# Hybrid block on Trainium2: the state-space part cut in eight chunks, the second feed-forward moved up behind the first

**Profiler page.** One profiled execution on the slowest core, in us unless ns is written; L12 is line 12 of the kernel. 1 busy time (PEld: TensorE's weight loads), 2 busy tenths in 40 slices (PEclk: granted clock), 3 DMA queues, 4 the chain that ended last, 5 costly groups with the idle time before them and its releaser, 6 DMA issues.

```text
span 480.0 us, 8756 instructions; the slowest of 8 cores (473.7 to 480.0 us)
## 1 busy us (share of the span) xinstructions
PE 370.4 (77%) x3089; PEld 241.0 (50%) x3089; DVE 381.3 (79%) x715; ACT 277.2 (58%) x602; POOL 201.4 (42%) x282
## 2 busy tenths in 40 slices
PE   0646696777775667999988879686589699999966
PEld 0333272363554534666645645353255456666643
DVE  2177959979896798999998897784599898999861
ACT  2031151351625867888879755866766966775541
POOL 2083303723202355687767443432333432653320
PEclk9955977975987789999999979659889989999997
DMA  7650000000000000000000000000000000000000
GB/s 204 100 167 2 1 1 1 1 1 2 1 3 0 0 1 2 1 2 1 0 2 3 0 1 1 1 1 0 1 1 2 22 1 23 25 23 23 23 23 23
DMA packets 9614, 8.31 MB, mean 17 GB/s; under 512 B 1873, under 2 KB 9314, under 8 KB 9570
## 3 DMA queue, kind: packets, MB, share of 16 engines
q1 hardware_dynamic: 9570, 7.74, 6.2%
HBM read 5.64 MB, written 2.10 MB: 16 GB/s over the span
## 4 chain that ended last, share of the span: by engine, by line
PE 26%; ACT 10%; issue 8%; DVE 3%; POOL 3%; POOLq 0%; ACTq 0%; DVEq 0%
PE banks L1196 13%; PE banks L1243 8%; ACT f_xT L1297 2%; PE banks L1256 1%; ACT L1389 1%; POOL f_t L1134 1%; PE banks L1179 1%; ACT L1326 1%; PE banks L1190 1%; PE banks L1281 1%; DVE f_s_conv L1567 1%; ACT f_unused L1332 1%; PE banks L1182 1%; ACT f_silu L1326 1%; ACT w_rows L1391 1%
## 5 line engine op out<-in xcount | busy, mean ns | idle before, releaser
L1134 POOL TENSOR_TENSOR f_t<-f_t,f_inverse 128x960 f32<-128x960 f32 (+2 forms) x38 | 60.5, 1592 | 89.5 <-DVE f_inverse L1556 89.4
L1196 PE MATMUL banks<-gateT,f_xT 128*128 128x192 f16 (+1 forms) x384 | 72.7, 339 | 30.7 <-ACT f_xT L1297 30.7
L1196 PE MATMUL banks<-upT,f_xT 128*128 128x512 f16 (+1 forms) x384 | 68.1, 317 | 0.0
L1196 PEld LDWEIGHTS banks<-gateT,f_xT 128*128 128x128 f16 x384 | 35.6, 104 | 59.9 <-ACT f_xT L1297 36.2
L1526 DVE SCALAR_TENSOR_TENSOR f_total<-f_magic,f_t 128x960 f32<-128x960 f32 (+2 forms) x38 | 39.3, 1034 | 24.2 <-ACT f_magic L1307 23.9
L1196 PEld LDWEIGHTS banks<-upT,f_xT 128*128 128x128 f16 x384 | 33.7, 100 | 17.2 <-issue 0.2
L1499 DVE TENSOR_REDUCE f_scale<-f_t 128x60 f32<-128x960 f32 (+2 forms) x38 | 37.6, 990 | 4.8 <-ACT f_t L1338 1.9
L1541 DVE SCALAR_TENSOR_TENSOR f_on_grid<-f_magic,f_total 128x960 f16<-128x960 f32 (+2 forms) x38 | 38.0, 999 | 0.6
L1307 ACT ACTIVATE f_magic<-f_t 128x960 f32<-128x960 f32 (+2 forms) x38 | 33.2, 873 | 1.8 <-POOL f_t L1134 1.4
L1179 PE MATMUL banks<-ident,f_parts 128*128 128x128 f16 x320 | 29.6, 225 | 5.5 <-ACT f_hT L1302 2.9
L1491 DVE SCALAR_TENSOR_TENSOR f_t<-banks,units,f_silu 128x704 f32<-128x704 f32 x32 | 28.1, 877 | 7.1 <-ACT f_silu L1326 7.0
(11 more groups left out here) (191 smaller groups left out, 897.3 us busy)
## 6 DMA issues: line engine op xcount, KB each, us to landing
x_res<-L_attn_a_x SPq DMA_DIRECT2D x4, 512.0 KB, 7.5
out<-x_res SPq DMA_DIRECT2D x8, 256.0 KB, 2.1
w_rows<-L_ffn_w_down SPq DMA_DIRECT2D x1, 704.0 KB, 16.7
w_rows<-L_ffn_w_gate SPq DMA_DIRECT2D x1, 640.0 KB, 7.4
w_rows<-L_ffn_w_up SPq DMA_DIRECT2D x1, 640.0 KB, 15.3
w_qkg<-L_attn_a_Wq SPq DMA_DIRECT2D x1, 128.0 KB, 4.0
w_qkg<-L_attn_a_Wk SPq DMA_DIRECT2D x1, 128.0 KB, 4.0
w_qkg<-L_attn_a_Wg SPq DMA_DIRECT2D x1, 128.0 KB, 3.9
```

The source lines that it names most:

```text
L1134: nc.gpsimd.tensor_tensor(t, t, broadcast(inverse[:, blocks].unsqueeze(2), [P, count, QBLOCK]), ALU.mult).then_inc(t_ready, 1)
L1196: last = nc.tensor.matmul(out[:, first:end], xT[:, n % 2, c], w[:, side, wc, first:end], start=j == 0, stop=j == len(passes) - 1)
```

**Starting point.**

- median of 3 runs: 481.93 us (480.99 to 483.3)
- the profiled execution, its time: 481.79 us
- its span (slowest core): 480.0 us
- spans of the eight cores: 473.7 to 480.0 us
- busy, share of the span: PE 77%, DVE 79%, ACT 58%, POOL 42%

**Reference program.**

```python
x = x + attn_a(_layernorm(x), ...)                 # gated linear attention
x = x + ffn(_layernorm(x), w_gate, w_up, w_down)   # first feed-forward
x = x + attn_b(_layernorm(x), ...)                 # state-space part
x = x + ffn(_layernorm(x), w_gate, w_up, w_down)   # second feed-forward, same weights

def ffn(x, ...):            # inter = 704, every operand quantized in blocks of 16
    h = silu(fp4_linear(x, w_gate)) * fp4_linear(x, w_up)
    return fp4_linear(h, w_down)

def attn_b(x, ...):         # N = 16 states
    xc = depthwise_conv(x, conv_w, taps=4, padding=1) + conv_b
    proj = xc @ Win + b_in
    delta, B_in, C = proj[..., :16], pair_means(proj[..., 16:48]), pair_means(proj[..., 48:])
    A = -exp(A_log); dA = softplus(delta) * A; A_bar = exp(dA)
    B_bar = where(abs(A) < 1e-4, 1 + dA/2 + dA*dA/6, (A_bar - 1) / A) * B_in
    h[t] = A_bar[t] * h[t-1] + B_bar[t]            # scan along the tokens
    return C * h @ Wout + b_out
```

**Change tried.** The state-space part takes chunks of 256 tokens, eight instead of four. A chunk needs the first tile of the next one for its last taps. Its steps are now: first tap on ACT two steps ahead of START, tap 1 on DVE one step ahead, taps 2 and 3 and the projection in START, logarithms and `soft` in START + 1, decays and the whole scan in START + 2, the addition of the pair in START + 3 and ahead of the scale of that step's quantization. `soft` moves from the step behind the logarithms to the end of their own step. A START comes every second step, from 10 to 24. GAP = 3 goes, so the second feed-forward's first tile is in step 16, and the pipeline has 38 steps behind the three that fill it in place of 41. In ACT's order the row sums of the last layer come ahead of the logarithms.

```diff
-    GAP = 3
-    turns = 2 * tiles + GAP
+    turns = 2 * tiles
...
-    HALF = seq // 2
-    per_half = HALF // P
+    CHUNK = 2 * P
+    per_chunk = CHUNK // P
+    CHUNKS = seq // CHUNK
...
-    START = [tile + Y_BEHIND + 2 + later for tile, later in zip(last_tile, (0, 1, 0, 1))]
-
+    START = [per_chunk * (u + 1) + Y_BEHIND + 2 for u in range(sequences * CHUNKS)]
+
+    FIRST_TAP_STEP = [step - 2 for step in START]
+    NEAR_TAP_STEP = [step - 1 for step in START]
     PROJECT_STEP = START
-    TAP_STEP = [step - 1 for step in PROJECT_STEP]
-    LOG_STEP = [step + 1 for step in PROJECT_STEP]
-    SOFT_STEP = [step + 1 for step in LOG_STEP]
-    SCAN_STEP = [step + 1 for step in SOFT_STEP]
-    PAIRS = per_half // 2
-    PAIR_STEP = [step + 1 + i for step in SCAN_STEP for i in range(PAIRS)]
+    LOG_STEP = [step + 1 for step in START]
+    SCAN_STEP = [step + 2 for step in START]
+    PAIR_STEP = [step + 3 for step in START]
...
-            state_space_logarithms(k)
             if k + 3 >= tiles:
                 row_sums(k + 3)
+            state_space_logarithms(k)
...
         def state_space_decays(k):
-            if k in SOFT_STEP:
-                u = SOFT_STEP.index(k)
+            if k in SCAN_STEP:
+                u = SCAN_STEP.index(k)
                 act.wait_ge(soft_ready, u + 1)
...
-            if k in SOFT_STEP:
-                u = SOFT_STEP.index(k)
-                dve.wait_ge(log_ready, u + 1)
-                if u == 0:
-                    dve.wait_ge(s_bias_step, BIAS_STEPS)
-                nc.vector.scalar_tensor_tensor(soft, s_ps[DELTA], b_neg[:], soft, ALU.max, ALU.add).then_inc(soft_ready, 1)
+            if k in PAIR_STEP:
+                j = PAIR_STEP.index(k)
+                dve.wait_ge(pair_done, j + 1)
+                pair = x_res[:, per_chunk * j:per_chunk * (j + 1), :]
+                nc.vector.tensor_tensor(pair, pair, pair_ps, ALU.add).then_inc(pair_added, 1)
...
-            fold_taps(k)
+            near_taps(k)
+            far_taps(k)
             scan(k)
...
+        def near_taps(k):
+            if k in NEAR_TAP_STEP:
+                u = NEAR_TAP_STEP.index(k)
+                dve.wait_ge(tap_ready, DC * (u + 1))
+                fold(u, (1,))
+
+        def far_taps(k):
             if k in PROJECT_STEP:
                 u = PROJECT_STEP.index(k)
...
+                dve.wait_ge(s_normT_ready, last_tile(u) + 1)
+                fold(u, (2, 3))
...
-            scale_inputs(k)
+            soften(k)
```

More of the change, by code:

```diff
@@ L957, in feed_forwards_and_state_space, with last_tile @@
     sequences = tiles // per_seq
-    HALF = seq // 2
-    per_half = HALF // P
+    CHUNK = 2 * P
+    per_chunk = CHUNK // P
+    CHUNKS = seq // CHUNK
     FLAT = 1e-4
     DELTA, B_ROWS, C_ROWS = (slice(kind * QUADRANT, kind * QUADRANT + N) for kind in range(3))
-    last_tile = [s * per_seq + (per_half if h == 0 else per_seq - 1) for s in range(sequences) for h in range(2)]
-    START = [tile + Y_BEHIND + 2 + later for tile, later in zip(last_tile, (0, 1, 0, 1))]
-    PROJECT_STEP = START
-    TAP_STEP = [step - 1 for step in PROJECT_STEP]
-    LOG_STEP = [step + 1 for step in PROJECT_STEP]
-    SOFT_STEP = [step + 1 for step in LOG_STEP]
-    SCAN_STEP = [step + 1 for step in SOFT_STEP]
-    PAIRS = per_half // 2
-    PAIR_STEP = [step + 1 + i for step in SCAN_STEP for i in range(PAIRS)]
+    def last_tile(u):
+        return per_chunk * (u + 1) if u % CHUNKS < CHUNKS - 1 else per_chunk * (u + 1) - 1
+    START = [per_chunk * (u + 1) + Y_BEHIND + 2 for u in range(sequences * CHUNKS)]
+    FIRST_TAP_STEP = [step - 2 for step in START]
+    NEAR_TAP_STEP = [step - 1 for step in START]
+    PROJECT_STEP = START
+    LOG_STEP = [step + 1 for step in START]
+    SCAN_STEP = [step + 2 for step in START]
+    PAIR_STEP = [step + 3 for step in START]
     def sb(what, shape, dtype=F32):
@@ L1011, in feed_forwards_and_state_space @@
     s_normT = sb("s_normT", [P, sequences, DC, LEFT + seq + RIGHT])
[L1013 to L1017, removed]
+    s_conv = sb("s_conv", [P, CHUNKS, DC, CHUNK])
+    soft, decay, taylor, b_bar = (before.quantizer.w[0:N, i * CHUNK:(i + 1) * CHUNK] for i in range(4))
+    state = before.quantizer.w[0:N, 4 * CHUNK:6 * CHUNK].rearrange("n (h l) -> n h l", h=2)
+    gated = sb("gated", [N + 1, CHUNK])
     a, flat, a_neg, a_inv, a_flat, not_flat = (sb(w, [N, 1]) for w in ("a", "flat", "a_neg", "a_inv", "a_flat", "not_flat"))
@@ L1020, in feed_forwards_and_state_space @@
     b_neg, decay_bias = sb("b_neg", [N, 1]), sb("decay_bias", [N, 1])
-    s_ps, pair_ps = banks[0:rows, 3], banks[:, 4].rearrange("p (t d) -> p t d", t=2)
+    s_ps, pair_ps = banks[0:rows, 3, 0:CHUNK], banks[:, 4].rearrange("p (t d) -> p t d", t=2)
     sum_ready, mean_ready, squares_ready, var_ready, root_ready, shift_ready, norm_ready = (
@@ L1055, in live @@
     def live(n):
-        return 0 <= n < tiles or tiles + GAP <= n < turns
+        return 0 <= n < turns
     def through(n):
-        return max(0, min(n + 1, tiles)) + max(0, min(n + 1, turns) - tiles - GAP)
+        return max(0, min(n + 1, turns))
     def slot_live(k):
@@ L1075, in tile_of @@
     def tile_of(n):
-        return n if n < tiles else n - tiles - GAP
+        return n % tiles
     def x_tile(i):
@@ L1103, in heads_before, with chunk_cols @@
         return max(0, min(k - Y_BEHIND - 1, tiles))
-    def half_cols(u):
-        return HALF - (u % 2)
+    def chunk_cols(u):
+        return CHUNK - (u % CHUNKS == CHUNKS - 1)
     def sync(sp):
@@ L1121, in gpsimd @@
         nc.gpsimd.memset(s_normT[:, :, :, LEFT + seq:], 0.0).then_inc(s_cleared, 1)
-        nc.gpsimd.memset(s_conv[:, 1, :, HALF - 1:], 0.0).then_inc(s_cleared, 1)
+        nc.gpsimd.memset(s_conv[:, CHUNKS - 1, :, CHUNK - 1:], 0.0).then_inc(s_cleared, 1)
         nc.gpsimd.memset(gated[:], 1.0).then_inc(s_cleared, 1)
@@ L1251, in state_space_pair @@
                 j = PAIR_STEP.index(k)
-                pe.wait_ge(gated_ready, j // PAIRS + 1)
+                pe.wait_ge(gated_ready, j + 1)
                 wait_some(pe, pair_added, j)
-                for t in range(2):
-                    first = ((j % PAIRS) * 2 + t) * P
-                    last = nc.tensor.matmul(pair_ps[:, t], gated[:, first:first + P], ssm.w_out[:],
+                for t in range(per_chunk):
+                    last = nc.tensor.matmul(pair_ps[:, t], gated[:, t * P:(t + 1) * P], ssm.w_out[:],
                                             start=True, stop=True)
@@ L1280, in state_space_project @@
                 for c in range(DC):
-                    last = nc.tensor.matmul(s_ps, ssm.w_mean[:, c], s_conv[:, u % 2, c],
+                    last = nc.tensor.matmul(s_ps, ssm.w_mean[:, c], s_conv[:, u % CHUNKS, c],
                                             start=c == 0, stop=c == DC - 1)
@@ L1406, in first_tap @@
         def first_tap(k):
[L1407 to L1412, removed]
+            if k in FIRST_TAP_STEP:
+                u = FIRST_TAP_STEP.index(k)
+                s, h, cols = u // CHUNKS, u % CHUNKS, chunk_cols(u)
+                act.wait_ge(s_normT_ready, per_chunk * (u + 1))
+                wait_some(act, projected, u + 1 - CHUNKS)
                 for c in range(DC):
-                    nc.scalar.activation(s_conv[:, h, c, 0:cols], s_normT[:, s, c, h * HALF:h * HALF + cols], ACT.Identity,
+                    nc.scalar.activation(s_conv[:, h, c, 0:cols], s_normT[:, s, c, h * CHUNK:h * CHUNK + cols], ACT.Identity,
                                          scale=ssm.tap[:, c, 0:1], bias=ssm.conv_b[:, c:c + 1]).then_inc(tap_ready, 1)
@@ L1532, in feed_forward @@
                 nc.vector.bn_aggr(s_mv[:, i % 2], s_bn[:]).then_inc(s_stats, 1)
[L1533 to L1537, removed]
             if late:
@@ L1556, in feed_forward, with fold, soften @@
                 nc.vector.reciprocal(inverse[:, s], scale[:, p, s]).then_inc(inverse_ready, 1)
-        def fold_taps(k):
+        def fold(u, taps):
+            s, h, cols = u // CHUNKS, u % CHUNKS, chunk_cols(u)
+            for tap in taps:
+                for c in range(DC):
+                    wait_some(dve, conv_step, FOLDS * u + (tap - 2) * DC + c + 1)
+                    sums = s_conv[:, h, c, 0:cols]
+                    nc.vector.scalar_tensor_tensor(sums, s_normT[:, s, c, h * CHUNK + tap:h * CHUNK + tap + cols],
+                                                   ssm.tap[:, c, tap:tap + 1], sums, ALU.mult, ALU.add).then_inc(conv_step, 1)
+        def near_taps(k):
[4 more added lines that the diff above has]
+        def far_taps(k):
             if k in PROJECT_STEP:
                 u = PROJECT_STEP.index(k)
[L1561 to L1574, removed]
+                dve.wait_ge(s_normT_ready, last_tile(u) + 1)
+                fold(u, (2, 3))
+        def soften(k):
+            if k in LOG_STEP:
+                u = LOG_STEP.index(k)
+                dve.wait_ge(log_ready, u + 1)
+                if u == 0:
```

(8 more changed lines are left out.)

**Forecast.** DVE was taken as the bound: some 193.5 us of work at near 7% idle makes the stretch from step 10 208 to 210 us, 10 to 12 us less, the rest unchanged; forecast 471.5 us, range 465 to 478.

**Outcome.** New time over old: 1.0438, so slower.

The changed kernel takes 502.54 us (median of 4 runs, 502.04 to 505.34) against 481.87 us for the kernel before in the same job: a ratio of 1.0438, 95% interval 1.0391 to 1.0485. It is slower by 20.7 us. The profiled execution, the 505.34 one, has a span of 503.5 us on its slowest core; the eight cores lie between 494.2 and 503.5 us.

The account below looks back on a forecast made before the run.

Parts of the forecast that it names:

- What sets the pace: Behind attention, DVE sets the pace wherever slots are full: busy 49.36 of 54 us from 224 to 278.
- DVE's work: From step 10 to the last full slot, DVE's busy time goes from about 187 us to some 193.5 us.
- The idle share: Step 10 to last full slot: DVE idle near 7%, under the full stretches' 9%, as chunk work fills its waits.
- The other way to the end: Chunk work makes ACT late for DVE, both waiting in order: idle 15%, stretch 228 us, kernel about 489 us; slower 0.06.
- The table loads: On ACT, eight more loads of 1.28 us, about 10 us, fit its idle time on average.
- The empty steps: Stretches from 278 to 355 us hold 20 us of idle DVE time; six partial slots become three full ones.

**Why the prediction was wrong.**

The prediction was 471.5 us with a range of 465 to 478; the kernel takes 502.5 us, 4.4% slower than before.

- **What sets the pace.** The prediction took DVE as the pace of every full step, from windows of the kernel before in which DVE was busy 49.36 of 54 us. In the changed kernel a ring through ACT, DVE, POOL and PE, each waiting for the one before, takes 23.9 us for two steps in which DVE has 19.6 us of work, and earlier pairs take 26.6 us. With DVE's waits for ACT's logarithms and decays cut, two steps took 19.8 us: there DVE is the pace.
- **DVE's work.** The estimate was 193.5 us from step 10 to the last full slot: twice as many of the convolution's taps and of the scan's instructions, each half as long, less what the merged slots save. Measured: 193.05 us. This term was right.
- **The idle share: the step that failed.** The prediction said 7%, "because chunk work now fills the place where DVE waited for POOL and ACT". Some of that did happen: the waits ahead of `total`, an instruction of DVE's rounding in every step, fell from 23.9 to 10.1 us. But the idle share came out at 20% (47 of 240 us; the kernel before had 15%, 33 of 220 us), because the same edit put two new waits of DVE for ACT into every chunk: 24.4 us for the logarithms at the end of their step and 13.3 us for the decays in the middle of the next, 3.6 us for both together before. Neither was priced. With both cut, DVE was idle for 11.5 of 210 us, 5.5%: the forecast share fits a kernel without them. The change's own lines show where they come from: ACT's logarithm, `soft` (the one DVE instruction that turns the logarithm into the input of the decays), ACT's decays and DVE's scan each had a step between them and the next, or at least half of one, and now the last three follow each other across engines within one step and its neighbour's end.
- **The main cause** is the shortened chain between ACT and DVE: `soft`, decays and scan of a chunk now follow each other so closely that they close a ring, and DVE stands idle in every chunk. Runs show it. With DVE's part of the chain reading a constant buffer in place of ACT's results, ACT's decays not waiting for `soft`, and every instruction kept, the kernel took 466.6 us, 36.0 us less. With only the decays' link to the scan cut it took 478.6 us, 24.0 us less. With only `soft`, and so the wait for the logarithms, moved from the end of its step into the next it took 503.0 us, no less: the lost time reappeared as a wait for the decays ahead of the scan, 33.4 us of it.
- **The other way to the end.** The prediction's rival, each engine waiting in order for the other, was half of the right mechanism. It was priced at 489 us, from an idle share of 15%, and any slower outcome got a chance of 6%. But it put the reason in ACT's load (table loads, decays and taps in every pair of steps). ACT's load wasn't it: in the run that kept all of ACT's work and cut only the waits, DVE was busy for 198.5 of 210 us. Its average load (174 of 240 us) said nothing, since a ring leaves each engine idle in turn.
- **The table loads.** They were taken to fit ACT's idle time. Of the load ahead of silu that is right: with Identity in place of Silu, and so without that load, the kernel took 503.8 us. The one ahead of the logarithms stands on the ring in the timeline; no run removed it. The Trainium skill, "ScalarE: Activation LUTs", section "What ACT_TABLE_LOAD costs", puts a switch at 1283 ns for the load and 1380 ns for a drain. The trace here agrees with the first number and shows no second: the instruction ahead of the load ends at 344.01 us (start 343.81, 0.20 us long), the load runs from 344.02 to 345.30, and the exponential behind it starts at 345.31.
- **The empty steps.** They were said to hold 20 us of idle DVE time, of which the merging would keep 10 to 12. With the three steps put back, the changed kernel took 505.7 us, so their removal is worth some 3.2 us as the kernel now stands, hardly more than the noise. Nor did all 20 us lie in the half-filled steps: those ran from about 284 to 338 us, where DVE was idle for 15.2 us. That a removed step gives back so little because a ring sets the length of those that remain is argued from the timeline, and no run tests it alone.

The loss can be followed from run to run. The shorter chain in the kernel before, halves and empty steps kept: 491.2 us, 9.6 us more than the 481.6 us of that job. From there to eight chunks of 256 with the short chain and the empty steps (505.7 us): 14.5 us more. This step changes more than one thing: the chunks' length, the place of the taps and of the pair's addition in DVE's order, and the place of the row sums in ACT's. That the ring turns eight times in place of four is the likely reason, but none of these was run alone. Without the empty steps (502.5): 3.2 us less. That eight chunks with the longer chain would be faster than before wasn't tried: the scan of a chunk would then come behind the projection of the next, and both use the same PSUM buffer.

The clock adds to it. In the pairs from 257.7 to 311 us, which take 26.6 us each, TensorE's granted clock is 0.79; in the next, of 23.93 us, it is 0.86; from step 10 to the last full slot it is 0.86, against 0.91 in the kernel before and 0.98 with both waits cut. Six matmuls of the gate projection take 2.74 us behind PE's waits of 1.64 and 0.83 us, at a granted clock of 0.50 (the lower level, 1.2 GHz), and 1.47 us later in the same ring, at 1.00 (2.4 GHz): the lower level costs that turn 1.3 us there. How much of the 20.7 us is due to the clock alone no run here separates.

**What to carry to other kernels.**

In a software pipeline across engines that each run their instructions in program order, count for each chain how many times it crosses engines within one step, and place the consumer where its producer's own program order has already passed; the timelines of before give both times. An engine's busy share, even 91%, is a pace only as long as no chain closes within its period: a stage less in the chain can cost more over all turns than the steps it saves at the ends (here 9.6 us with four chunks already, against some 3.2 us for three steps). The largest wait in a list need not be on the ring: take it away alone and see whether it comes back elsewhere.

**What the runs showed of the hardware.**

- The size of a wait did not tell what it cost. Moving DVE's larger wait for ACT, the 24.4 us for the logarithms, changed 502.5 into 503.0 us; cutting the smaller, the 13.3 us for the decays, gave 478.6 us. With the smaller gone, cutting the larger as well, and with it ACT's wait for DVE's result, gave another 12.0 us.
- The granted clock of TensorE was 0.86 from step 10 to the last full slot in the changed kernel, where PE is busy 198 of 240 us, and 0.98 with both of DVE's waits cut, where it is busy 183 of 210 us. The gaps ahead of the matmuls of the ring were 0.8 to 2.2 us each, and PE's longest wait in the stretch was 2.4 us.
- Three tiny POOL instructions on 128 x 1 values (1.07, 0.96 and 0.26 us) make up 2.3 us of a 23.9 us turn.
